# Holding the normalised input by key thirds in memory that the attention takes over

## The chip, the cores and the metric

The kernel runs on the 8 NeuronCores of one Trainium2 chip, two dies of four cores. Each core computes a quarter of the output channels of one of the two images; every core runs the same program. The time of a run is that of the slowest core, in microseconds (us). Each core has its own engines: TensorE (PE; its weight loads are shown as PEld), VectorE (DVE), ScalarE (ACT), GpSimd (POOL) and SyncE (SP), which here only issues DMAs.

## The reference, cut to what matters

Two layers are added to an input x of 2 x 48 x 48 x 768 in fp32. The first is attention over all 2304 positions of an image, with 12 heads of 64 and relative positions by row and column; the second is a Fourier mixer. The change touches only the first.

```python
qkv = (x.reshape(B, S, dim) @ qkv_w + qkv_b).reshape(B, S, 3, nh, hd)   # x is group-normalised here
attn = jnp.einsum('bqc,bkc->bqk', q * scale, k)
rel_h = jnp.einsum('bhwc,hkc->bhwk', r_q, Rh)
rel_w = jnp.einsum('bhwc,wkc->bhwk', r_q, Rw)
attn = (attn.reshape(B*nh, h, w, h, w) + rel_h[:, :, :, :, None] + rel_w[:, :, :, None, :]).reshape(B*nh, S, S)
attn = jax.nn.softmax(attn, axis=-1)
out = (attn @ v)
return out @ proj_w + proj_b
```

## The kernel before

The program has three functions, `prepare`, `attend` and `mix`, each a block of its own. Every engine runs its own list of instructions in order and waits on semaphores; at the end of a block all engines meet in a barrier. Every core computes the attention of its whole image and projects it to its own channels.

`prepare` loads x as six tiles of 128 channels by 2304 positions (L374) and normalises it. All fp32 products are made of an upper and a lower part: x is split into `xh` and `xl`, weights likewise. The positions are stored in the order of three *key thirds*: third j holds columns 16j to 16j+15 of all 48 rows. TensorE first makes queries and keys of the six pairs of heads (L532) and the logits of the relative positions (L515), and SP stores them to scratch in HBM (`qHL`, `kHL`, `relH`, `relW`). Then come the value products (L581): 36 slots of 18 matmuls, 18 tiles of 128 positions for each half of the channels. VectorE adds the bias (L800), ScalarE's queue stores the result to `vD` (L654). Among these matmuls are put guests, which `first_guests` places: 108 units of the *max pass* of pair 0, spread from slot FIRST_SLOT = 3 on. A unit multiplies 128 queries (`qa`) with a third of the keys (`ka`), both with rows for the relative positions under them (L551), and VectorE takes the maximum of each row (L779). The keys' one-hot rows are cast by VectorE in `set_hot` (L771). SP loads keys and queries for the units (L455, L458), here in six pieces with three copies of each query, one for each third.

`attend` runs over 6 pairs of heads. A pair has 90 slots: 5 chunks of 480 queries (the last 384) by 18 key tiles. In each slot TensorE makes the scores of two heads in two matmuls each (L1340 with `q0` and `k0`, L1341 with `q1` and `k1`), ScalarE takes exponentials (L1425), VectorE sums them (L1492), and two slots later TensorE multiplies them with the values (L1313). `q1` holds 113 rows: queries again, column logits, 8 rows of row logits for the present group of rows, and the negated maximum. The 8 rows are exchanged as the slots go: after the scores of a slot SP issues two loads of row logits (`load_rows`, L929) for the slot three further on. Further SP loads are queries of a later chunk (`load_q`), keys and values of the next pair (`load_kv`), and the maxima (`load_max`, L960). The key tiles come in three groups of six slots. Guests in the slots are the units of the next pair's max pass (L1237, L1460), in pair 0 from slot 6 on; POOL's queue loads their operands (`load_ka`, `load_qa`, `load_strip`), and there the loop is over halves of the queries, thirds and heads, with one copy of each query.

At the start of `attend` SP issues, in order: one-hot rows to `stage`, six key loads, the maxima, 12 loads of queries and logits, the first values; then, when VectorE has cast the one-hot rows to `k1` (L1575), one-hot rows for the max pass, the identity and the second group of keys and values. TensorE's first score waits for keys, values, queries, maxima and the cast.

Of the kernel before, what the change touches and what calls it, by code (L numbers as in the profile page):

```python
# [61 lines left out]
def natural(ap):  # L62

    return ap.rearrange("p (j h w) -> p h j w", j=KG, w=KW)

# [63 lines left out]
def unit_slot(n, u):  # L129
# [6 lines left out]
             for n in range(LAST)]  # L136
KEY_SLOT = [[18 + 10 * (s * KG + j) for j in range(KG)] for s in range(2)]
# [44 lines left out]
PIECES0 = 6  # L182
HEAD_PIECES = PIECES0 // 2
PQ = S // HEAD_PIECES
# [3 lines left out]
FIRST_SLOT = 3  # L188
# [10 lines left out]
PRODUCT_AT = {p: n for n, p in enumerate(PRODUCTS)}  # L199

# [23 lines left out]

def prepare(nc, x_d, qkv_w, qk_bias, qkv_b, ident_d, ind_d, indT_d, rev_d, hot_max_d,
            qHL, kHL, vD, relH, relW, maxD):

    with ExitStack() as ctx:
# [9 lines left out]
        sb = tensor_in(ctx, "right")  # L238
        part_max = sb("part_max", [P, 2, KT, KG])
        mx = sb("max", [P, 2, KT])  # L240
        neg = sb("negated", [KT, 2, P], F32R)
# [3 lines left out]
        ident = sb("ident", [P, P])  # L245
# [15 lines left out]
        xh = sb("xn_hi", [P, CT, S], F32R)  # L261


        with ExitStack() as raw:
            xraw = tensor_in(raw, "left")("x_raw", [P, CT, S])
        xl = sb("xn_lo", [P, CT, S], F32R)
# [11 lines left out]
        vout = sb("v_out", [P, 2, VN])  # L278

# [6 lines left out]
        sb = tensor_in(ctx, "right")  # L286
        qa = [sb(f"qa{i}", [P, KG, PQ], F32R) for i in range(2)]
        ka = sb("ka", [P, 2, S], F32R)
# [34 lines left out]
        v_stored = [sem(f"v_stored{i}") for i in range(2)]  # L323
# [6 lines left out]
        max_stored = [sem(f"max_stored{s}") for s in range(2)]  # L330
# [4 lines left out]
        QAL0 = 3  # L335
        HN = GK // 2
        UP0 = UNITS // PIECES0
# [32 lines left out]
        with nc.Block() as block:  # L370
            @block.sync
            def _(sp):
                for ct in range(CT):
                    sp.dma_start(xraw[:, ct], x_d[ct * P:(ct + 1) * P]).then_inc(x_loaded[ct], 16)  # L374
# [74 lines left out]
                def load_qa(p):  # L449
                    s, cols = p // HEAD_PIECES, slice(p % HEAD_PIECES * PQ, (p % HEAD_PIECES + 1) * PQ)  # L450
                    d = qa[p % 2].bitcast(F32)
                    for dst, src in ((d[D:D + H], every_group(relH[0, s, 0, :, cols])),
                                     (d[0:D], every_group(qHL[0, s * D:(s + 1) * D, 0, cols])),
                                     (d[D + H:P], relW[0, s, 0].rearrange("(j k) q -> k j q", j=KG)[:, :, cols])):
                        sp.dma_start(dst, src).then_inc(qa_loaded[p % 2], 16)  # L455

                for s in range(2):
                    sp.dma_start(ka.bitcast(F32)[0:D, s], kHL[0, s * D:(s + 1) * D, 0]).then_inc(ka_loaded[s], 16)  # L458
                    load_qa(s)
                for p in range(2, PIECES0):  # L460

                    sp.wait_ge(unit_done, (p - 1) * UP0)
                    load_qa(p)
                for s in range(2):
                    sp.wait_ge(guest_read, FIRST_AT["turn", s] + 1)
                    sp.dma_start(maxD[0, s].rearrange("(t p) -> t p", p=P), neg[:, s].bitcast(F32)).then_inc(max_stored[s], 16)
                for s in range(2):
                    sp.wait_ge(max_stored[s], 16)
# [8 lines left out]
            def _(pe):  # L477
# [42 lines left out]
                for n, (i, c) in enumerate(PRODUCTS):  # L520
# [6 lines left out]
                    for wp, xp in ((0, xh), (0, xl), (1, xh)):  # L527
                        for ct in range(CT):
                            if i == 0 and k < 2 * CT:
# [3 lines left out]
                                                  natural(xp[:, ct])[:, Q0[c] // W:Q0[c] // W + ROWS[c]],  # L533
# [7 lines left out]
                def unit(u):  # L541

                    s, t, j, p = u // UH, u % UH // KG, u % KG, u // UP0
                    if u % UP0 == 0:
                        pe.wait_ge(qa_loaded[p % 2], (p // 2 + 1) * (QAL0 * 16))
                    if u % UH == 0:
                        pe.wait_ge(ka_loaded[s], 16)
                        pe.wait_ge(hot_set, 2)
                    at = t * P % PQ
                    for i in range(2):  # L550
                        mm = nc.tensor.matmul(guest_bank(("unit", u))[:, i, 0:HN], qa[p % 2][:, j, at:at + P],  # L551
                                              ka[:, s, j * GK + i * HN:j * GK + (i + 1) * HN], start=True, stop=True)
# [17 lines left out]
                for m in range(VT):  # L570
                    vh, t = m // KT, m % KT
                    if t == 0:
# [6 lines left out]
                    for xp, wp in ((xh, 0), (xh, 1), (xl, 0)):  # L579
                        for ct in range(CT):  # L580
                            mm = nc.tensor.matmul(psP[m % 2][:, 0:VN], xp[:, ct, t * P:(t + 1) * P], wv[:, vh, wp, ct],  # L581
# [8 lines left out]
            def _(act):  # L590
# [10 lines left out]
                def normalise(c):  # L601
                    r0, r1 = Q0[c] // W, Q0[c] // W + ROWS[c]
                    for ct in range(CT):
                        n = c * CT + ct
                        if n >= NXN:
# [3 lines left out]
                                             natural(xraw[:, ct])[:, r0:r1], ACT.Identity,  # L609
# [42 lines left out]
                for m in range(VT):  # L652
                    act.wait_ge(v_biased, m + 1)
                    act.dma_start(vD.rearrange("(v o) p t d -> v t p o d", v=VHALVES)[m // KT, m % KT],  # L654
                                  vout[:, m % 2].rearrange("p (o d) -> p o d", d=P)).then_inc(v_stored[m % 2], 16)
                for i in range(2):
                    act.wait_ge(v_stored[i], VT // 2 * 16)

            @block.vector
            def _(dve):  # L660
# [12 lines left out]
                for ct in range(CT):  # L673
                    dve.wait_ge(x_loaded[ct], 16)
                    for g in range(NTG):
                        nc.vector.bn_stats(stats[:, ct, g], xraw[:, ct, g * TG:(g + 1) * TG]).then_inc(st_done, 1)
# [27 lines left out]
                def split_x(c):  # L704
                    r0, r1 = Q0[c] // W, Q0[c] // W + ROWS[c]
                    for ct in range(CT):
# [3 lines left out]
                        hi, lo = (natural(x[:, ct])[:, r0:r1] for x in (xh, xl))  # L710
# [62 lines left out]
                def guest(what):  # L773
                    kind, i = what
                    bank, at = guest_bank(what), FIRST_AT[what]
                    if kind == "unit":
                        s, t, j = i // UH, i % UH // KG, i % KG
# [1263 lines left out]
```

## Time and profile before

| | |
|---|---|
| median of 3 runs | 1968.8 us (1968.49 to 2115.15) |
| the profiled execution | 1966.45 us |
| its span, core 3, the slowest of 8 | 1964.6 us |
| spans of the cores | 1941.4 to 1964.6 us |
| TensorE, VectorE, ScalarE, GpSimd busy | 93%, 75%, 39%, 12% |
| moved by DMA | 241.01 MB, 123 GB/s |

The span runs from the first to the last instruction of a core; the time of the execution has a little more around it. A share of busy time is an average over the three functions, so the rows below are taken by stage. Times in rows are us from the start of the span.

### The profile page before, as it was taken

To read this page: it belongs to the slowest core of one execution; us is meant where nothing else is said; L and a number is where in the kernel's file an instruction comes from. 1 tells how busy PE (TensorE), PEld (TensorE's weight loads), DVE (VectorE), ACT (ScalarE), POOL (GpSimd) and SP (SyncE) were. 2 spreads that over 40 slices of the span, in tenths; PEclk is the share of its full clock that TensorE was granted. 3 is DMA by queue.
4 is the path that set the end of the run, shared out by engine and by line. 5 is a ranking of instruction groups with operands and counts; after the bars stand their busy time and mean duration, and the time that the engine had idled before them with its cause. 6 is when DMAs were issued, how large, how long until landed. Compare 5 with 4: busy or idle time off the path is not lost. (4 is left out here: it accounts for less than half of the span.)

```text
span 1964.6 us, 29439 instructions; the slowest of 8 cores (1941.4 to 1964.6 us)
## 1 busy us (share of the span) xinstructions
PE 1827.2 (93%) x10734; PEld 1258.5 (64%) x10734; DVE 1483.0 (75%) x1789; ACT 770.0 (39%) x1471; POOL 226.8 (12%) x383
## 2 busy tenths in 40 slices
PE   2999999899938999999999998999999998999977
PEld 1888888799914556656666565655656564566657
DVE  5866666478827989999889997899989896666624
ACT  1545553100013444444444443444444444455431
POOL 0000000000011111212121211111121112011100
PEclk9999999999969999999999999999999999999988
DMA  6355566744285763644463535354454436332123
GB/s 184 111 171 167 179 191 188 191 102 94 70 172 119 156 136 94 152 105 115 96 169 84 136 86 136 106 126 105 105 137 109 104 87 157 102 99 61 36 59 111
DMA packets 194118, 241.01 MB, mean 123 GB/s; under 512 B 28819, under 2 KB 179959, under 8 KB 192903
## 3 DMA queue, kind: packets, MB, share of 16 engines
q1 hardware_dynamic: 163992, 197.33, 39.7%
q0 software_dynamic: 15104, 34.47, 7.3%
q10 hardware_dynamic: 14880, 7.35, 1.4%
q8 instruction: 86, 1.41, 0.3%
q14 instruction: 56, 0.46, 0.1%
HBM read 170.77 MB, written 68.27 MB: 122 GB/s over the span
## 5 line engine op out<-in xcount | busy, mean ns | idle before, releaser
L1425 ACT ACTIVATE attend_prob<-attend_s 128x480 f32<-128x480 f32 (+1 forms) x1080 | 540.5, 553 | 679.4 <-PE attend_s L1341 678.4
L1460 DVE TENSOR_REDUCE attend_part_max<-attend_guest 128x1 f32<-128x768 f32 x540 | 507.2, 950 | 119.1 <-PE attend_guest L1237 117.9
L1492 DVE TENSOR_TENSOR attend_prob_sum<-attend_prob_sum,attend_prob 128x960 f32<-128x960 f32 (+1 forms) x480 | 540.7, 1126 | 32.8 <-ACT attend_prob L1425 28.4
L1313 PE MATMUL attend_sum<-attend_prob,attend_v 128*64 128x480 f32 (+1 forms) x2160 | 481.8, 568 | 0.0
L1340 PE MATMUL attend_s<-attend_q_block,attend_k_block 128*128 128x480 f32 (+1 forms) x1080 | 418.3, 387 | 66.7 <-DMA attend_v<-v_scratch 34.4
L1341 PE MATMUL attend_s<-attend_q_block,attend_k_block 113*128 113x480 f32 (+1 forms) x1080 | 407.3, 377 | 0.0
L1237 PEld LDWEIGHTS attend_guest<-attend_ka,attend_qa 128*128 128x128 f32 x1080 | 183.4, 190 | 183.9 <-issue 107.9
L1237 PE MATMUL attend_guest<-attend_ka,attend_qa 128*128 128x384 f32 x1080 | 299.9, 365 | 0.1
L1340 PEld LDWEIGHTS attend_s<-attend_q_block,attend_k_block 128*128 128x128 f32 x1080 | 206.5, 191 | 133.8 <-issue 69.5
L1313 PEld LDWEIGHTS attend_sum<-attend_prob,attend_v 128*64 128x64 f32 x2160 | 134.2, 137 | 219.9 <-issue 135.7
L1341 PEld LDWEIGHTS attend_s<-attend_q_block,attend_k_block 113*128 113x128 f32 x1080 | 207.3, 192 | 13.8
L532 PE MATMUL prepare_product<-prepare_xn_hi,prepare_w_split 128*128 128x480 f32 (+1 forms) x720 | 174.5, 384 | 3.1 <-DVE prepare_xn_hi L711 2.8
L532 PEld LDWEIGHTS prepare_product<-prepare_xn_hi,prepare_w_split 128*128 128x128 f32 x720 | 131.8, 190 | 26.5 <-DVE prepare_xn_hi L711 3.6
L779 DVE TENSOR_REDUCE prepare_part_max<-prepare_guest 128x1 f32<-128x768 f32 x108 | 102.6, 957 | 28.8 <-PE prepare_guest L551 25.2
L581 PE MATMUL prepare_product<-prepare_wv_split,prepare_xn_hi 128*128 128x384 f32 x432 | 95.4, 340 | 0.8 <-ACT prepare_k_row L628 0.8
L532 PE MATMUL prepare_product<-prepare_xn_lo,prepare_w_split 128*128 128x480 f32 (+1 forms) x360 | 91.9, 386 | 0.0
L515 PEld LDWEIGHTS prepare_guest<-prepare_q_row,prepare_rel_tables 64*48 64x48 f32 x2304 | 76.2, 128 | 23.2 <-issue 15.5
L515 PE MATMUL prepare_guest<-prepare_q_row,prepare_rel_tables 64*48 64x48 f32 x2304 | 87.9, 232 | 0.0
L741 DVE TENSOR_TENSOR prepare_column_split<-prepare_guest,prepare_column_split 48x384 fp32r<-48x384 f32 x72 | 60.7, 843 | 32.6 <-ACT prepare_column_split L642 30.8
L581 PEld LDWEIGHTS prepare_product<-prepare_wv_split,prepare_xn_hi 128*128 128x128 f32 x432 | 77.9, 191 | 1.1 <-issue 1.1
L642 ACT ACTIVATE prepare_column_split<-prepare_guest 48x384 fp32r<-48x384 f32 x72 | 59.8, 830 | 37.2 <-PE prepare_guest L515 19.9
L532 PEld LDWEIGHTS prepare_product<-prepare_xn_lo,prepare_w_split 128*128 128x128 f32 x360 | 65.4, 190 | 10.4
(149 smaller groups left out, 1247.3 us busy)
## 6 DMA issues: line engine op xcount, KB each, us to landing
attend_q_block<-row_logits_scratch SPq DMA_DIRECT2D x720, 30.0 KB
attend_k_block<-k_split_scratch SPq DMA_DIRECT2D x108, 192.0 KB, 3.9
attend_q_block<-q_split_scratch SPq DMA_DIRECT2D x48, 360.0 KB
q_split_scratch<-prepare_qk_split SPq DMA_DIRECT2D x24, 480.0 KB, 3.5
k_split_scratch<-prepare_qk_split SPq DMA_DIRECT2D x48, 240.0 KB, 3.5
attend_q_block<-q_split_scratch SPq DMA_DIRECT2D x48, 240.0 KB
row_logits_scratch<-prepare_row_split SPq DMA_DIRECT2D x72, 144.0 KB, 3.4
column_logits_scratch<-prepare_column_split SPq DMA_DIRECT2D x36, 288.0 KB, 4.7
```

What stands on the lines that cost most here:

```text
L515: mm = nc.tensor.matmul(rel_bank(n, s)[:, u * W:(u + 1) * W], rev[head, axis, H - 1 - r:2 * H - 1 - r], q[:, r] if axis == 0 else q[:, :, ...
L532: mm = nc.tensor.matmul(psP[n % 2][:, 0:QN[c]], whl[:, i % 2, wp, ct], natural(xp[:, ct])[:, Q0[c] // W:Q0[c] // W + ROWS[c]], start=k == ...
L581: mm = nc.tensor.matmul(psP[m % 2][:, 0:VN], xp[:, ct, t * P:(t + 1) * P], wv[:, vh, wp, ct], start=k == 0, stop=k == 3 * CT - 1)
L741: nc.vector.tensor_tensor(rel_split(o, g, s, 1), rel_logits(o, g, s), rel_split(o, g, s, 0).bitcast(F32), ALU.subtract).then_inc(rel_lo, 1)
L779: nc.vector.tensor_reduce(part_max[:, s, t, j:j + 1], bank[:, :, 0:HN], mybir.AxisListType.XY, ALU.max).then_inc(guest_read, 1)
L1237: mm = nc.tensor.matmul(psG[g][:, i, 0:HN], qa[s][:, t * P:(t + 1) * P], ka[n % 2][:, s, j * GK + i * HN:j * GK + (i + 1) * HN], start=Tru ...
L1313: mm = nc.tensor.matmul(psO[s * D:(s + 1) * D, 0:QN[c]], v[:, key_tile(t), s * D:(s + 1) * D], prob[:, (n * SLOTS + m) % NPB, s, 0:QN[c]], ...
L1340: nc.tensor.matmul(out, k0[:, s, keys], q0[:, s, cols], start=True, stop=False)
L1341: nc.tensor.matmul(out, k1[:, s, keys], q1[:, s, j, cols], start=False, stop=True).then_inc(scores, 1)
L1425: nc.scalar.activation(prob[:, (n * SLOTS + m) % NPB, s, 0:QN[c]], psS[(2 * m + s) % NSB][:, 0:QN[c]], ACT.Exp).then_inc(exped, 1)
L1460: nc.vector.tensor_reduce(part_max[:, half, t, j:j + 1], psG[g][:, :, 0:HN], mybir.AxisListType.XY, ALU.max).then_inc(guest_read, 1)
L1492: nc.vector.tensor_tensor(sums, sums, prob[:, buf, :, 0:QN[c]], ALU.add).then_inc(added, 1)
```

## The change

The diff does these things:

- The normalised x is kept as `[third][part][channel tile][position]` in one tile `space`, 27,648 elements a partition, so that a whole third (upper and lower part, all channels) is one stretch. It is loaded into the same place, in three pieces a partition.
- The value products run over thirds (`v_slot`): all tiles of third 0 for both channel halves, then third 1, then third 2. When a third is done, its stretch is free.
- The attention's `k0`, `k1`, `q0`, `v` and most of `q1` are views of `space`: keys in third 0, `q0` and `q1` of chunk 0 in third 1, the values across third 1 and 2. `q1` is a piece for each chunk now. `prepare` loads them, once a third is free, from within the value products.
- Pair 0's max pass goes by the scheme of the other pairs (half, third, head), with `qa` and `ka0` shared between the functions; FIRST_SLOT is 5. The one-hot rows of `ka1` are loaded by DMA from a scratch copy; those of `k1` are cast in slots 13 and 14 of the value products.
- The maximum is loaded by chunk. The ends of `prepare` no longer wait for the last stores; the readers wait.

```diff
-FIRST_SLOT = 3
+FIRST_SLOT = 5
+def v_slot(m):
+    third, vh, i = m // VSLOTS3, m % VSLOTS3 // KT3, m % KT3
+    return vh, third * KT3 + i
...
+        self.x = self.space.rearrange("p (j a c k) -> p j a c k", j=KG, a=2, c=CT)
+        self.k0 = part(0, 2 * S).rearrange("p (s k) -> p s k", s=2)
+        self.k1 = part(2 * S, 2 * S)[0:QROWS].rearrange("p (s k) -> p s k", s=2)
+        self.q0 = part(4 * S, 2 * S).rearrange("p (s k) -> p s k", s=2)
...
-                    sp.dma_start(xraw[:, ct], x_d[ct * P:(ct + 1) * P]).then_inc(x_loaded[ct], 16)
+                    sp.dma_start(xraw[ct], x_d[ct * P:(ct + 1) * P].rearrange("p (j k) -> p j k", j=KG)).then_inc(x_loaded[ct], 16)
...
+                for group in range(5):
+                    load_for_units(group)
+                    if group == 2:
+                        sp.wait_ge(v_product, VSLOTS3)
+                    if group >= 2:
+                        for step in range(KL - 1):
+                            shared.load_kv(sp, 0, group - 2, step)
+                load_for_units(5)
+                store_max(0)
+                load_for_units(6)
+                sp.wait_ge(v_product, 2 * VSLOTS3)
+                for step in range(QL // 2):
+                    shared.load_q(sp, 0, 0, step)
+                load_for_units(7)
+                for step in range(QL // 2, QL):
+                    shared.load_q(sp, 0, 0, step)
+                load_for_units(8)
+                sp.wait_ge(max_stored[0], 32)
+                shared.load_max(sp, 0, 0)
+                load_for_units(9)
+                for i in range(2):
+                    sp.wait_ge(v_stored[i], (2 * VSLOTS3 + KT3) // 2 * 16)
+                for g in range(2):
+                    shared.load_kv(sp, 0, g, KL - 1)
+                store_max(1)
...
-                for i in range(2):
-                    act.wait_ge(v_stored[i], VT // 2 * 16)
...
+                    if m in (VSLOTS3 + 1, VSLOTS3 + 2):
+                        dve.wait_ge(hot_loaded, 3 * 16)
+                        nc.vector.tensor_copy(shared.k1[D:QROWS, m - VSLOTS3 - 1], wvraw[D:QROWS].rearrange("p t n -> p (t n)")
+                                              ).then_inc(shared.hot_set, 1)
...
-                        if c == 0 and t == 10:
+                        if c == 0 and 10 <= t < 10 + QC - QC_HALF:
...
-                            load_max(sp, n, 1)
+                            load_max(sp, n, QC_HALF + t - 10)
...
-                            load_max(sp, n + 1, 0)
+                            for i in range(QC_HALF):
+                                load_max(sp, n + 1, i)
...
+                pool.wait_ge(shared.hot_stored, 16)
+                for i in range(2):
+                    pool.wait_ge(shared.v_stored[i], VT // 2 * 16)
+                    pool.wait_ge(shared.first_max_stored[i], 32)
+                for s in range(2):
+                    pool.wait_ge(scores, 2 * FIRST_KEYS[s])
                     for j in range(KG):
                         load_ka(pool, 1, s, j)
+                    pool.wait_ge(scores, 2 * FIRST_QUERIES[s])
+                    shared.load_qa(pool, 1, s, 0, qa_loaded[s])
```

What this does to the order on SP, first before, from the last store of `prepare` on (`UNCONDITIONAL_BRANCH` is the step from one block to the next; the sizes behind a load are partitions by elements):

```order
L466 DMA maximum_scratch<-prepare_negated 18x128 [waits prepare_guest_read] x2
L370 UNCONDITIONAL_BRANCH [waits prepare_max_stored1,prepare_max_stored0]
L1003 UNCONDITIONAL_BRANCH [waits barrier_Pool_Activation_PE_DVE_SP_release]
L1006 DMA attend_stage<-in_hot 49x2304
L971 DMA attend_k_block<-k_split_scratch 64x3x256 x6
L960 DMA attend_q_block<-maximum_scratch 1x3x960 x2
L954 DMA attend_q_block<-q_split_scratch 64x2x480 x2
L954 DMA attend_q_block<-q_split_scratch 64x3x480 x2
L954 DMA attend_q_block<-column_logits_scratch 16x3x480 x4
L954 DMA attend_q_block<-row_logits_scratch 8x3x480 x4
L974 DMA attend_v<-v_scratch 128x3x256
L1015 DMA attend_stage<-in_hot_max 64x2304 [waits attend_hot_set]
```

And SP in the change, from the last wait within the value products on; keys and queries have been issued by then:

```order
L338 DMA space<-maximum_scratch 1x3x480 [waits shared_first_max_stored0]
L338 DMA space<-maximum_scratch 1x3x480
L293 DMA qa<-column_logits_scratch 16x1152 [waits prepare_unit_done]
L352 DMA space<-v_scratch 128x3x256 [waits shared_v_stored1,shared_v_stored0]
L352 DMA space<-v_scratch 128x3x256
L591 DMA maximum_scratch<-prepare_negated 9x128 [waits prepare_guest_read]
L591 DMA maximum_scratch<-prepare_negated 9x128
L493 UNCONDITIONAL_BRANCH
L1079 UNCONDITIONAL_BRANCH [waits barrier_Pool_Activation_PE_DVE_SP_release]
L352 DMA space<-v_scratch 128x3x256
L332 DMA space<-row_logits_scratch 8x2x480 [waits attend_scores]
L332 DMA space<-row_logits_scratch 8x2x480
```

Of what stood behind the barrier, one value load is left there, the third group's.

VectorE at the first guests of the value products (CAST is the one-hot rows, TENSOR_REDUCE a unit's maximum), before:

```order
L800 TENSOR_TENSOR prepare_v_out<-prepare_product,prepare_v_bias 128x384 [waits prepare_v_product]
L800 TENSOR_TENSOR prepare_v_out<-prepare_product,prepare_v_bias 128x384 [waits prepare_v_stored0,prepare_v_product]
L771 CAST prepare_ka<-prepare_wv_raw 64x2304 [waits prepare_qk_stored1,prepare_qk_stored2,prepare_qk_stored0,prepare_product]
L771 CAST prepare_ka<-prepare_wv_raw 64x2304
L779 TENSOR_REDUCE prepare_part_max<-prepare_guest 128x1 [waits prepare_unit_done] x4
```

and now:

```order
L955 TENSOR_TENSOR prepare_v_out<-prepare_product,prepare_v_bias 128x384 [waits shared_v_stored1,prepare_v_product]
L955 TENSOR_TENSOR prepare_v_out<-prepare_product,prepare_v_bias 128x384 [waits shared_v_stored0,prepare_v_product]
L921 CAST ka<-prepare_wv_raw 64x2304 [waits prepare_qk_stored1,prepare_qk_stored2,prepare_qk_stored0,prepare_product]
L921 CAST ka<-prepare_wv_raw 64x2304
L929 TENSOR_REDUCE prepare_part_max<-prepare_guest 128x1 [waits prepare_unit_done] x4
```

The casts stay right ahead of the first unit's maximum and have moved with it by two slots; the bias ahead of them is that of slot 4 where it was that of slot 2.

## Rows read from the trace of the kernel before

**Rows 1.** Span and mean granted clock of the slowest core.

```profile
core 3: 1964.6 us, clock 0.976
```

**Rows 2.** Engines by stage: query/key products, value products, attention; columns in the first row.

```profile
core 3: us, PE busy (x) PEld busy (x) DVE busy (x) ACT busy (x) POOL busy (x), PEclk, DMA share, GB/s
100.00:380.00 280.00, 278.96 (x3119) 231.63 (x3119) 173.27 (x257) 122.75 (x188) 0.00 (x0) 1.00 0.61 181
380.00:540.00 160.00, 150.10 (x848) 149.10 (x846) 123.60 (x150) 0.00 (x0) 0.00 (x0) 0.97 0.42 96
800.00:1200.00 400.00, 396.52 (x1845) 241.00 (x1843) 361.83 (x391) 185.21 (x366) 74.93 (x134) 1.00 0.48 117
```

**Rows 3.** TensorE's timeline, value products; start, duration, line, operands, [idle before <- releaser].

```profile
382.92 2.24 PE L581 MATMUL prepare_product<-prepare_wv_split,prepare_xn_hi 128*128 128x384 f32 x12
...
386.04 0.69 PE L581 MATMUL prepare_product<-prepare_wv_split,prepare_xn_hi 128*128 128x384 f32 x3
394.26 0.98 PE L551 MATMUL prepare_guest<-prepare_ka,prepare_qa 128*128 128x384 f32 x2 [7.54 <-DMA prepare_qa<-column_logits_scratch]
```

**Rows 4.** VectorE's timeline there: bias of slot 2 and the casts.

```profile
386.24 0.56 DVE L800 TENSOR_TENSOR prepare_v_out<-prepare_product,prepare_v_bias 128x384 f32<-128x384 f32 x1 [2.56 <-PE prepare_product L581]
386.83 2.63 DVE L771 CAST prepare_ka<-prepare_wv_raw 64x2304 fp32r<-64x2304 f32 x2
```

**Rows 5.** The engine table for four short stretches.

```profile
15.00:20.00 5.00, 0.00 (x0) 0.00 (x0) 4.61 (x10) 0.11 (x1) 0.00 (x0) 1.00 0.99 345
386.04:394.26 8.22, 0.69 (x4) 0.39 (x4) 3.19 (x3) 0.00 (x0) 0.00 (x0) 0.66 1.03 219
394.26:399.00 4.74, 4.74 (x15) 4.74 (x16) 2.11 (x3) 0.00 (x0) 0.00 (x0) 0.51 1.06 227
604.85:610.93 6.08, 6.08 (x14) 2.40 (x14) 0.00 (x0) 1.14 (x2) 0.00 (x0) 0.53 0.84 128
```

**Rows 6.** Timeline of all engines at the boundary of the two functions.

```profile
537.35 0.96 PE L581 MATMUL prepare_product<-prepare_wv_split,prepare_xn_lo 128*128 128x384 f32 x4
...
538.35 0.56 DVE L800 TENSOR_TENSOR prepare_v_out<-prepare_product,prepare_v_bias 128x384 f32<-128x384 f32 x1 [0.44 <-PE prepare_product L581]
538.94 0.37 ACTq L654 DMA_DIRECT2D v_scratch<-prepare_v_out  x1
...
541.57 1.28 ACT L1425 ACT_TABLE_LOAD   x1 [165.11 <-PEq L370]
...
553.95 0.57 SPq L974 DMA_DIRECT2D attend_v<-v_scratch  x1
...
567.65 0.74 PE L1340 MATMUL attend_s<-attend_q_block,attend_k_block 128*128 128x480 f32 x1 [29.34 <-DMA attend_v<-v_scratch]
```

**Rows 7.** TensorE's timeline in pair 0, and one gap in pair 1.

```profile
572.72 1.95 PE L1313 MATMUL attend_sum<-attend_prob,attend_v 128*64 128x480 f32 x8
580.68 0.77 PE L1340 MATMUL attend_s<-attend_q_block,attend_k_block 128*128 128x480 f32 x1 [6.02 <-DMA attend_q_block<-row_logits_scratch]
...
587.17 0.49 PE L1340 MATMUL attend_s<-attend_q_block,attend_k_block 128*128 128x480 f32 x1
...
604.85 0.77 PE L1340 MATMUL attend_s<-attend_q_block,attend_k_block 128*128 128x480 f32 x1 [6.10 <-DMA attend_q_block<-row_logits_scratch]
...
692.20 0.56 PE L1340 MATMUL attend_s<-attend_q_block,attend_k_block 128*128 128x480 f32 x1 [2.37 <-DMA attend_q_block<-row_logits_scratch]
...
993.49 0.45 PE L1340 MATMUL attend_s<-attend_q_block,attend_k_block 128*128 128x384 f32 x1 [2.19 <-DMA attend_q_block<-row_logits_scratch]
```

**Rows 8.** POOL's first and last DMA issue for head 0 of pair 1.

```profile
569.89 3.32 POOL L993 DMA_DIRECT2D attend_ka<-k_split_scratch  x3 [28.25 <-PE attend_s L1341]
...
575.75 0.50 POOL L981 DMA_DIRECT2D attend_qa<-column_logits_scratch  x1
```

**Rows 9.** The line that loads maxima: duration of an issue, ns min/median/max.

```profile
L960 SPq DMA_DIRECT2D attend_q_block<-maximum_scratch x24: 652/692/992, 545.9 to 1666.6; - x24
```

**Rows 10.** The page's group of products on the upper part; busy us, mean ns.

```profile
L532 PE MATMUL prepare_product<-prepare_xn_hi,prepare_w_split 128*128 128x480 f32 (+1 forms) x720 | 174.5, 384 | 3.1 <-DVE prepare_xn_hi L711 2.8
```

More of the change, by code:

```diff
@@ L260, in prepare @@
         rev = sb("rel_tables", [P, 2, NREL])
[L261 to L266, printed above, removed]
+        xh, xl = ([shared.x[:, :, a, ct] for ct in range(CT)] for a in range(2))
+        xraw = [shared.xraw[:, :, 1, ct] for ct in range(CT)]
         with ExitStack() as early:
@@ L278, in prepare @@
         vout = sb("v_out", [P, 2, VN])
+        part_max = sb("part_max", [P, 2, KT, KG])
+        mx = sb("max", [P, 2, KT])
+        neg = sb("negated", [KT, 2, P], F32R)
         with ExitStack() as early:
@@ L322, in prepare @@
         v_biased = sem("v_biased")
-        v_stored = [sem(f"v_stored{i}") for i in range(2)]
+        v_stored = shared.v_stored
         qa_loaded = [sem(f"qa_loaded{i}") for i in range(2)]
@@ L329, in prepare @@
         max_set = sem("max_set")
-        max_stored = [sem(f"max_stored{s}") for s in range(2)]
+        max_stored = shared.first_max_stored
         w_view = qkv_w.rearrange("(t p) n -> p t n", p=P)
@@ L467, in _, with load_for_units @@
-                for s in range(2):
-                    sp.wait_ge(max_stored[s], 16)
+                    shared.load_qa(sp, 0, s, 0, qa_loaded[s])
+                sp.wait_ge(hot_set, 2)
+                sp.dma_start(hotD, ka.bitcast(F32)[D:P, 0]).then_inc(shared.hot_stored, 16)
+                sp.dma_start(wvraw[D:QROWS].rearrange("p t n -> p (t n)"), hot_d).then_inc(hot_loaded, 16)
+                def load_for_units(group):
+                    half, j, s, _ = unit_place(group * GU)
+                    sp.wait_ge(unit_done, (group + 1) * GU)
+                    if j + 1 < KG:
+                        shared.load_strip(sp, 0, s, half, j + 1, qa_loaded[s])
+                    elif half == 0:
+                        shared.load_qa(sp, 0, s, 1, qa_loaded[s])
@@ new lines, in store_max @@
+                def store_max(half):
+                    sp.wait_ge(guest_read, FIRST_AT["turn", half] + 1)
+                    for s in range(2):
+                        sp.dma_start(maxD[0, s].rearrange("(i t p) -> i t p", i=2, p=P)[half],
+                                     neg[s * (KT // 2):(s + 1) * (KT // 2), half].bitcast(F32)).then_inc(max_stored[half], 16)
+                for group in range(5):
[5 more added lines that the diff above has]
+                            shared.load_kv(sp, 0, group - 2, step)
@@ L541, in unit @@
                 def unit(u):
[L543 to L546, printed above, removed]
+                    half, j, s, t = unit_place(u)
+                    if t == 0:
+                        pe.wait_ge(qa_loaded[s], half * QA_ROUND + (QA_LOADS + j) * 16)
+                    if u < 2 * GU and t == 0:
                         pe.wait_ge(ka_loaded[s], 16)
                         pe.wait_ge(hot_set, 2)
-                    at = t * P % PQ
+                    at = t * P
                     for i in range(2):
-                        mm = nc.tensor.matmul(guest_bank(("unit", u))[:, i, 0:HN], qa[p % 2][:, j, at:at + P],
+                        mm = nc.tensor.matmul(guest_bank(("unit", u))[:, i, 0:HN], qa[s][:, at:at + P],
                                               ka[:, s, j * GK + i * HN:j * GK + (i + 1) * HN], start=True, stop=True)
@@ L841, in attend @@
             sb = tensor_in(early, "right")
-            stage = sb("stage", [P, S])
-            qa = [sb(f"qa{i}", [P, HALF], F32R) for i in range(2)]
-            ka = [sb(f"ka{i}", [P, 2, S], F32R) for i in range(2)]
+            sb("max_pass", [P, 2 * HALF + 2 * S], F32R)
+            ka1 = sb("ka1", [P, 2, S], F32R)
+        qa, ka = shared.qa, [shared.ka0, ka1]
         x1 = tensor_in(keep, "right")("x1", [TT, NTT, CO])
@@ L909, in attend @@
         a_view = aD[0:LAST].rearrange("o p q -> p o q")
-        def both(d, n, part):
-            return d[n, :, part].rearrange("s k q -> k s q")
         def tile_bank(tile):
@@ L1004, in _ @@
             def _(sp):
[L1006 to L1018 removed]
+                load_kv(sp, 0, 2, KL - 1)
                 def load_projection(m):
@@ L1340, in pair @@
                             nc.tensor.matmul(out, k0[:, s, keys], q0[:, s, cols], start=True, stop=False)
-                            nc.tensor.matmul(out, k1[:, s, keys], q1[:, s, j, cols], start=False, stop=True
+                            nc.tensor.matmul(out, k1[:, s, keys], q1[c][:, s, j], start=False, stop=True
                                              ).then_inc(scores, 1)
```

306 lines of the change are left out of this document (154 added, 152 removed).

## The prediction, on record before the result

> **What bounds the kernel now.** I read the spans of the cores first, then the table of engines by stage, then the timelines where the table shows a hole. Core 3 is the slowest at 1964.6 us [rows 1], and the profiled execution took 1966.45 us, 1.85 more than its span. By stage, TensorE is busy 279 of 280 us in the query/key products and 396.5 of 400 us in the middle of the attention, in both at a granted clock of 1.00, the upper level of 2.4 GHz [rows 2]. There only less TensorE work would help, and the change has none. The value products (380 to 540) are the exception: 150 busy of 160. So I looked for holes of TensorE. There are three groups.
>
> - One wait of 7.54 us in the value products before the first unit of the max pass, for its queries [rows 3]. Behind it the clock is at 0.51 for 4.74 us [rows 5].
> - 29.34 us at the boundary between preparation and attention, until the first operands land [rows 6]. The reader is to see three parts in it: the last value store is issued at 538.94, nothing starts until 541.5, and then SP issues one load after another until that of the values at 553.95, whose landing frees TensorE at 567.65.
> - Two waits of 6.02 and 6.10 us for row logits in the first slots of pair 0, with TensorE at half clock around them: its 0.40 us from matmul to matmul become 0.22 only near 587, and slot 10 takes 6.08 us at a clock of 0.53 [rows 5, 7].
>
> I cost the change as three terms for these, and two for what it adds.
>
> **Term 1, the value products.** Slots without a guest follow each other every 386.04 - 382.92 = 3.12 us [rows 3]. FIRST_SLOT goes from 3 to 5, so slot 5 begins at 386.04 + 2 x 3.12 = 392.28 and its first unit, after 3 matmuls, is wanted 0.52 us later, at 392.80. Before, 6 broadcast loads with 3 copies of each query stood ahead of it; now key and query loads are 2.36 MB for both heads where they were 3.54 MB (shapes of the loads, 4 bytes each). Head 0's operands landed by 394.26 when its part was 1.77 MB; now it is 1.18 MB, first in the queue, so at the 219 GB/s of that stretch [rows 5] 0.59 MB less is 2.7 us less: 391.6, in time. But VectorE rounds the one-hot rows only at FIRST_SLOT, behind the bias of slot 4: before, the two casts ended at 386.83 + 2.63 = 389.46, which is 3.42 us after the slot's product, and were hidden by the load [rows 3, 4]. Now they end at 392.28 + 3.42 = 395.70 and TensorE waits 2.90 us for them. That is the next thing that is late. Does the clock fall in such a gap? After a gap of 2.37 us the first matmul of 480 columns took 0.56 us, where 0.49 is the upper level's and 0.77 the lower's; after 2.19 us one of 384 columns took 0.45 [rows 7]. So the answer is near both ways, and I charge half of the fall after the long wait. That fall cost half of 4.74 us, 2.4 [rows 5], so 1.2. The two casts that set the key rows for the attention now lie in slots 13 and 14 (1.3 us each, from the same casts [rows 4]); VectorE has 123.6 busy of 160 us there [rows 2] and three guest banks ahead; I charge 0.5 us, with ends 0 and 2.6. Sum: before 7.54 + 2.37 = 9.9, after 2.9 + 1.2 + 0.5 = 4.6, saved **5.3** (ends 0 and 9.9: the units late as before, or no wait at all). Unit, product and reduce counts are the same, so all else in the stage is equal.
>
> **Term 2, the boundary.** The 21 loads that the first six slots of chunk 0 need (6 of keys, 12 of queries and logits, 2 of maxima, 1 of values) now stand in SP's order before the last unit, those of the next six slots too; the last of them is freed by the value store of slot 29, six slots (26 us: the 33 slots from 386.04 to 538.31 take 152.3 us less 9.9 of term 1, 4.3 each [rows 3, 6]) before the end. The longest of the loads that TensorE waited for took 567.65 - 553.95 = 13.7 us behind a full queue [rows 6], so they are hidden. What stays: VectorE's last bias, ScalarE's issue until 538.94 + 0.37 = 539.31, and the barrier. ScalarE's wait for the landing of the store and SP's for the maxima are gone (2.2 us, 539.3 to 541.5). TensorE ended at 538.31, so the gap becomes 1.0 plus 0.2 for the barrier, 1.2 us. Saved **28.1**. Lower end 26.1, if the 541.5 start is set by something else in the barrier.
>
> **Term 3, the first slots of pair 0.** From 567.65 to 610.93 are slots 0 to 10, 43.3 us [rows 5, 6]. At the upper clock and without waits: slots 0 to 4 worked from 567.65 to 572.72 + 1.95 = 574.67 and from 580.68 to 587.17, 13.5 us at the lower level, so 6.75; slots 5 to 9 lasted from 587.17 to 604.85 less 6.10 and 0.2, 11.4; slot 10 half of 6.08, 3.0 [rows 5, 7]. That is 21.2, so at most 22.1 us go. What remains late:
> - The Exp table load (1.28 us [rows 6]) now starts with the first matmuls; three score banks cover all but some 0.6 us.
> - Slot 6 holds the first unit of pair 1. POOL now first waits for the value and maximum stores (2.1 us or so), then issues 3 key and 3 query loads. From POOL's first issue to the end of its sixth were 569.89 to 576.25, in a full queue [rows 8]. 1.18 MB at 219 GB/s is 5.4 us [rows 5], so with half of that issue time they land 2 + 3.2 + 5.4 = 10.6 us after the start, and slot 6 would begin after 6.75 + 2 = 8.8. A wait of 2 us.
> - Row logits for slots 3 to 10: SP issues two more maximum loads at slot 0 (2 x 0.69 [rows 9]) and the queries of chunk 1 from slot 3. The 12 key loads of groups 1 and 2 (2.4 MB), which stood ahead of the rows when TensorE waited 6.02 and 6.10, are gone from this stretch. I charge 1.5 us of waits, and 2.5 us for one fall of the clock.
>
> Together 6.6, saved 22.1 - 6.6 = **15.5**, ends 3 and 22.
>
> The Trainium skill's "DMA: Bandwidth & Descriptors", under "Queues, rings and completion order", says that each DMA engine takes turns between the queues it has work for, packet by packet. By that rule SP's 0.88 MB of values and queries, which stand ahead of the row logits of slot 6, would get half of the 219 GB/s while POOL's loads move, 4.0 us more, and the sum would be 1926. The rows cannot tell the queues' shares apart; the first rival prices the collision by rows.
>
> **Term 4, added.** The maximum now comes in 2 loads for each of 5 chunks, 10 a pair where it was 4: 6 x 0.69 = 4.1 us more of SP's time a pair [rows 9], in slots 10 to 12 of chunk 0 and slot 2 of chunk 4. Behind them row loads queue, which are issued three slots (7 us) ahead. I charge 1 us over the kernel; ends 0 and 7 (1.4 us once in each of 5 pairs). **Term 5:** x is loaded in 3,072-byte pieces instead of 9,216. The load ran at 345 GB/s, the query loads with 3,072-byte pieces at 219 [rows 5]; 7.08 MB at those rates differ by up to 12 us, but the latter read scratch that had just been written while stores ran. I take 1 us.
>
> **Sum:** 5.3 + 28.1 + 15.5 - 1 - 1 = 46.9 us. Against the profiled execution 1966.45 that gives 1919.6; its own time is 2.35 below the median of the runs, 1968.8, so the forecast is 1968.8 - 46.9 = **1922 us**. All cores run the same program, so the slowest stays about the slowest.
>
> **Rivals.**
> 1. *The loads collide again in pair 0.* In the first 16 us the order now puts 2.36 MB of POOL's loads beside 0.39 MB of values and 1.4 MB of queries of chunk 1 from SP, near 260 GB/s where 219 was the rate in a full stretch [rows 5]. If TensorE again waits twice for about 6 us and runs slots 0 to 4 at the lower level (12.1 + 6.75, less 6.6 already charged), 12 us come back: 1934. For it: before, POOL issued these loads at 569.9 just ahead of the 6.02 wait [rows 7, 8]. Against: 2.4 MB of keys is gone. Chance 0.20.
> 2. *All of it is hidden,* neither casts nor units are late: 9.9 + 28.1 + 21 = 59, 1910. For it: only estimates stand in the way. Against: the casts' place in VectorE's order. Chance 0.14.
> 3. *Slower: the x operand with its new stride.* TensorE reads x in runs of 16 elements, between which it jumps, now by 36,864 bytes where it was 3,072. There are 720 product matmuls on the upper part, busy 174.5 us or 0.24 each [rows 10], and by the code half as many on the lower. From 46.9 / 1,080 = 43 ns more for each, 18%, the gain is gone; at 50 ns it is 1922 + 54 = 1976. Against: the jumps of today cost nothing visible, the stage is 99.6% busy at the upper clock [rows 2]. Chance 0.03.
> 4. *It does not do what it says:* SP hangs in one of its waits in order (units, then products, then stores) and operands land after the boundary, so that half of term 2 stays: 1936. Every wait is met slots ahead by the order. Chance 0.03.
>
> **Numbers.** 0.60 for the forecast, whose own range by the bounds is 1914 to 1930. What a measurement of this kernel can tell from no change is about 2%, 39 us, so the line lies at 1929.4. Faster by more: 0.57 of the forecast, 0.14, and 0.05 of rival 1, 0.76. Slower 0.02, the rest 0.22 within. The range reaches to rival 2 and past rival 1: 1910 to 1936.
>
> **What would show it.** The gap at the boundary near 1.2 us; a wait in slot 5 of the value products that ends with a CAST and not a load; slot 10 of pair 0 some 25 us after the first score; the query/key stage unchanged in length. It is wrong if the first score comes over 5 us after the last value matmul, or if the products start over 5 us later.

## The result, and the profile after

The changed kernel took 1939.24 us (median of 4 runs, 1935.62 to 1944.8) where the kernel before took 1968.64 beside it: a ratio of 0.9863, 95% interval 0.9843 to 0.9883. It gains 29 us where 46.9 were forecast, lies outside the range of 1910 to 1936, and the gain of 1.4% is within the 2% that I had drawn as the line. In some executions the cores of one die, or of both, show a lower granted clock and take some per cent longer; ratios and stages here are of the others alone, while a median can hold both. The profiled execution took 1935.62 us; its slowest core:

```profile
core 7: 1933.6 us, clock 0.982
```

I cut every profile at the same marks of TensorE (first product, first and last value product, first score of each pair) and took the mean of the eight cores, so that no single core decides. The forecast terms were read from core 3 alone, which matters below. "Again" is a second set of the changed kernel (below).

```
stage, us                    before  changed  again   forecast   measured (changed, again)
start to first product         43.9     44.4   44.2      +1        +0.5   +0.3
query/key products            332.3    335.7  332.3       0        +3.4    0.0
value products                160.9    159.8  159.6      -5.3      -1.1   -1.3
gap at the boundary            28.5      1.7    1.7     -28.1     -26.8  -26.8
pair 0                        231.4    223.2  222.9     -15.5      -8.2   -8.5
  its chunk 0                  57.9     44.5   44.0                -13.4  -13.9
  its chunk 2                  48.6     52.3   52.6                 +3.7   +4.0
pairs 1 to 5                 1046.4   1049.0 1050.5      +1        +2.6   +4.1
what follows                  106.8    107.7  107.2       0        +0.9   +0.4
sum                          1950.2   1921.5 1918.4     -46.9     -28.7  -31.8
```

Two of the forecast terms came about half or less, and pair 0 and the later pairs hold costs that had no term, or a small one.

The boundary, TensorE and ScalarE of core 7 (answers [rows 6]; start, duration, line, [idle before <- releaser]):

```profile
541.74 0.95 PE L733 MATMUL prepare_product<-prepare_wv_split,space 128*128 128x384 f32 x4
...
543.32 0.37 ACTq L806 DMA_DIRECT2D v_scratch<-prepare_v_out  x1
...
544.14 1.28 ACT L1515 ACT_TABLE_LOAD   x1 [161.92 <-PEq L493]
...
544.36 0.46 PE L1431 MATMUL attend_s<-space 128*128 128x480 f32 x1 [1.67 <-PEq L493]
```

The reader is to see that no DMA stands behind the last wait: 29.34 us have become 1.67, which are the last bias addition, the last store's issue and the barrier. The value products, all engines (answers [rows 3, 4]):

```profile
401.44 1.02 DVE L955 TENSOR_TENSOR prepare_v_out<-prepare_product,prepare_v_bias 128x384 f32<-128x384 f32 x2 [7.55 <-DMA v_scratch<-prepare_v_out]
...
402.14 0.85 PE L733 MATMUL prepare_product<-prepare_wv_split,space 128*128 128x384 f32 x3 [3.94 <-DVE prepare_v_out L955]
402.49 2.63 DVE L921 CAST ka<-prepare_wv_raw 64x2304 fp32r<-64x2304 f32 x2
...
405.27 0.98 PE L703 MATMUL prepare_guest<-ka,qa 128*128 128x384 f32 x2 [2.27 <-DVE ka L921]
```

The wait for the cast is there, 2.27 us. Ahead of it stands one that I had not foreseen: TensorE waits 3.94 us for a bias addition, and VectorE for the landing of an earlier value store, 7.55 us: the store of slot 1, issued at 389.47, lands 11.9 us later. On the eight cores the two waits of TensorE are 2.64 to 3.94 us and 1.86 to 2.38 us. From issue to landing the stores of the value tiles take, in the kernel before (core 3) and in the changed one (core 7):

```profile
DMA to landing us min/median/max: 2.1/2.1/16.2
```

```profile
DMA to landing us min/median/max: 2.1/2.1/11.9
```

The longest is that of slot 1 in both. Then waits of TensorE in slots 42 to 53 of pair 0, where [rows 7] showed those at its start:

```profile
655.86 0.49 PE L1431 MATMUL attend_s<-space 128*128 128x480 f32 x1 [2.19 <-DMA space<-row_logits_scratch]
...
670.97 0.48 PE L1431 MATMUL attend_s<-space 128*128 128x480 f32 x1 [1.50 <-DMA space<-row_logits_scratch]
675.66 0.49 PE L1431 MATMUL attend_s<-space 128*128 128x480 f32 x1 [0.89 <-DMA space<-row_logits_scratch]
681.87 0.48 PE L1431 MATMUL attend_s<-space 128*128 128x480 f32 x1 [1.16 <-DMA space<-row_logits_scratch]
```

Slot 48 begins at 670.97. Just ahead of it, and of the last two waits, POOL issues a load that its timeline of before does not have in this pair:

```profile
669.55 0.51 POOL L1184 DMA_DIRECT2D attend_ka<-one_hot_scratch  x1 [3.94 <-PE attend_s L1432]
```

Last the engine table (columns as in [rows 2]) for two stretches of the query/key products:

```profile
60.00:80.00 20.00, 20.00 (x85) 17.57 (x84) 18.88 (x39) 13.24 (x21) 0.00 (x0) 0.86 0.35 113
100.00:380.00 280.00, 280.00 (x3099) 233.68 (x3098) 173.25 (x258) 122.54 (x189) 0.00 (x0) 0.97 0.61 180
```

TensorE has no hole in either, but the granted clock is 0.86 and 0.97 where [rows 2] had 1.00. In the records it is 0.81 in stretches of 6 to 24 us: one near 60 us on all cores, two more after 312 us on cores 4 to 7 alone, and a last one of 6 us on cores 6 and 7.

### The profile page after: what moved, and what is told of

Same layout as the page of the kernel before. It is cut to its first block and busy times, and to the rows that moved or that the text cites. A ratio compares the mean times of both kernels' runs of the same rounds, so it can differ in the third digit from the quotient of the medians.

```text
span 1933.6 us, 29473 instructions; the slowest of 8 cores (1914.1 to 1933.6 us)
## 1 busy us (share of the span) xinstructions
PE 1829.2 (95%) x10734; PEld 1260.2 (65%) x10734; DVE 1475.2 (76%) x1785; ACT 768.4 (40%) x1471; POOL 225.9 (12%) x385
## 5 line engine op out<-in xcount | busy, mean ns | idle before, releaser
L1400 PE MATMUL attend_sum<-attend_prob,space 128*64 128x480 f32 (+1 forms) x2160 | 479.4, 565 | 0.0
L1431 PE MATMUL attend_s<-space 128*128 128x480 f32 (+1 forms) x1080 | 417.0, 386 | 35.3 <-DMA space<-row_logits_scratch 20.2
L1432 PE MATMUL attend_s<-space 113*128 113x480 f32 x864 | 331.4, 384 | 0.0
L1400 PEld LDWEIGHTS attend_sum<-attend_prob,space 128*64 128x64 f32 x2160 | 133.6, 137 | 218.7 <-issue 134.2
L1431 PEld LDWEIGHTS attend_s<-space 128*128 128x128 f32 x1080 | 204.7, 190 | 107.5 <-issue 39.0
L684 PE MATMUL prepare_product<-space,prepare_w_split 128*128 128x480 f32 (+1 forms) x1080 | 258.3, 392 | 2.9 <-DVE space L861 2.9
L684 PEld LDWEIGHTS prepare_product<-space,prepare_w_split 128*128 128x128 f32 x1080 | 204.3, 197 | 35.1 <-DVE space L861 3.6
L1321 PE MATMUL attend_guest<-ka,qa 128*128 128x384 f32 x648 | 178.8, 363 | 0.0
L1432 PEld LDWEIGHTS attend_s<-space 113*128 113x128 f32 x864 | 164.6, 191 | 12.9
L733 PE MATMUL prepare_product<-prepare_wv_split,space 128*128 128x384 f32 x648 | 131.8, 338 | 4.7 <-DVE prepare_v_out L955 3.9
```

The source lines that it names most:

```text
L684: mm = nc.tensor.matmul(psP[n % 2][:, 0:QN[c]], whl[:, i % 2, wp, ct], by_rows(xp[ct])[:, Q0[c] // W:Q0[c] // W + ROWS[c]], start=k == 0, ...
L733: mm = nc.tensor.matmul(psP[m % 2][:, 0:VN], xp[ct][:, t // KI, t % KI * P:(t % KI + 1) * P], wv[:, vh, wp, ct], start=k == 0, stop=k == 3 ...
L1321: mm = nc.tensor.matmul(psG[g][:, i, 0:HN], qa[s][:, t * P:(t + 1) * P], ka[key_buffer(n)][:, s, j * GK + i * HN:j * GK + (i + 1) * HN], s ...
L1400: mm = nc.tensor.matmul(psO[s * D:(s + 1) * D, 0:QN[c]], v[:, v_tile(t), s * D:(s + 1) * D], prob[:, (n * SLOTS + m) % NPB, s, 0:QN[c]], s ...
L1431: nc.tensor.matmul(out, k0[:, s, keys], q0[:, s, cols], start=True, stop=False)
L1432: nc.tensor.matmul(out, k1[:, s, keys], q1[c][:, s, j], start=False, stop=True).then_inc(scores, 1)
```

## Experiments

Each kernel is compared by its ratio to the kernel before on the same chip, and by the stages of its profile. The ratios of the single edits have intervals that meet that of the changed kernel, so by time alone none of them is told from it; what each is worth is read from the stages.

**Input layout alone.** The kernel before with the input by thirds:

```diff
+        xs = sb("xn_parts", [P, 2 * CT * S], F32R).rearrange("p (j a c k) -> p j a c k", j=KG, a=2, c=CT)
+        xh, xl = ([xs[:, :, a, ct] for ct in range(CT)] for a in range(2))
-                    sp.dma_start(xraw[:, ct], x_d[ct * P:(ct + 1) * P])...
+                    sp.dma_start(xraw[ct], x_d[ct * P:(ct + 1) * P].rearrange("p (j k) -> p j k", j=KG))...
```

> Kernel before with only the layout of the input changed: kept by key thirds, upper and lower part side by side, as in the changed kernel. Theory A, the layout is what took 3.4 us more in the query/key products: granted clock at 0.81 in short stretches there, stage 336 us on the mean of the cores instead of 332.3, about 1972 us. Theory B, these stretches are a state of the run and not of the layout: stage 332 to 333, 1969. The load of the input in pieces of 3,072 bytes starts the products 0.5 us later in both; the prediction had 1 with an end at 12.

Ratio 0.9991 (0.9969 to 1.0012). Products 332.6 us, first product at 45.0 instead of 43.9, everything else within 0.6 us but the tail (+1.0). Its slowest core in the middle of the products, and the group of products (answers [rows 10]; it holds both parts here, 0.234 us each where the upper part alone had 0.242):

```profile
100.00:380.00 280.00, 279.24 (x3120) 232.24 (x3115) 173.63 (x258) 122.57 (x188) 0.00 (x0) 1.00 0.60 180
...
L531 PE MATMUL prepare_product<-prepare_xn_parts,prepare_w_split 128*128 128x480 f32 (+1 forms) x1080 | 252.4, 385 | 2.9 <-DVE prepare_xn_parts L710 2.9
```

The new stride costs nothing (rival 3 falls), the load in 3,072-byte pieces about 1 us, and the 0.81 is not there: theory B.

**The changed kernel again,** no edit.

> The changed kernel once more, as it is. Theory B of the input's layout: the stretches at a granted clock of 0.81 in the query/key products belonged to that one execution: the stage takes 332 to 334 us on the mean of the cores, not 335.7, and no such stretch is in the profile. Theory A: they come back at about the same places. In the other stages it repeats what was seen: value stage 159 to 161, pair 0 222 to 224 with chunk 2 at 52, pair 5 at 217.

Median 1941.63 us, ratio 0.9878 (0.9815 to 0.9941). Slowest core, the same two stretches:

```profile
60.00:80.00 20.00, 20.00 (x93) 17.12 (x92) 19.21 (x39) 13.89 (x22) 0.00 (x0) 1.00 0.34 113
100.00:380.00 280.00, 279.24 (x3122) 232.23 (x3121) 173.94 (x258) 122.69 (x189) 0.00 (x0) 1.00 0.61 181
```

Products 332.3 us, as before the change. None of the seven experiments' profiles, all with the new layout, has a 0.81 stretch. So the 3.4 us belong to one execution; the other stages repeat within 1.5 us.

**One-hot loads later.**

```diff
+HOT_SLOT = [69, 72]
-                                if n == 0 and j == 0:
+                        if n == 0 and m == HOT_SLOT[s]:
                                     load_hot(s)
```

> Changed kernel with POOL's two loads of the one-hot rows (590 KB each, into the second key buffer of the max pass) moved from slots 18 and 48 of pair 0 to slots 69 and 72, where nothing is loaded for this pair. Theory, missed term: they are what lengthened chunk 2 of pair 0 from 48.6 to 52.3 us. Chunk 2 goes back to about 48.6, chunk 3 and 4 gain at most 1 us, the kernel takes 3 to 4 us less than the changed one, about 1936 where that took 1939. Rival, the chunk is longer because the row loads now meet POOL's key loads at another phase: chunk 2 stays at 52, the time at 1939.

Ratio 0.9833 (0.981 to 0.9856). Chunk 2 of pair 0 takes 48.2 us (52.3, 52.6 again, 48.6 before), its slots 48 to 53 take 14.3 instead of 18.1 to 18.4, chunk 3 stays at 43.0, chunk 4 at 38.5. TensorE's waits in chunk 2 of core 7, first of the changed kernel again, then of this one:

```profile
PE attend_s L1431 <- DMA space<-row_logits_scratch: 4.8, 4, 1.9
```

```profile
PE attend_s L1432 <- DMA space<-row_logits_scratch: 2.9, 3, 1.4
```

So 4 us of pair 0 were two DMAs of 590 KB in the wrong slots. Chunk 1, which holds slot 18, takes 44.4 us instead of 45.1 and 45.3. What is left of waits before slot 48 (slots 42 to 47 last 19.0 us where the same slots of pairs 1 to 4 last 13.8) the kernel before has too, with 19.4.

**Casts early.**

```diff
+CAST_SLOT = 3
-                    if m == FIRST_SLOT:
+                    if m == CAST_SLOT:
                         set_hot()
```

> Changed kernel with the two casts of the one-hot key rows done at slot 3 of the value products, as before the change, while the first unit stays in slot 5. Theory, the prediction's term 1 with a second wait it did not see: the wait of 2.27 us that ended with the cast goes, the wait of 3.94 us for the bias addition, which itself waits for the landing of a value store, stays: value stage 2 us shorter, 1937. Rival, units would have been late for their loads anyway: the first unit then waits some 2 us for key or query operands and the stage keeps its 159.8 us.

Ratio 0.9868 (0.9846 to 0.9889). Value stage 157.4 us, 2.3 less than the changed kernel's two profiles (159.7). Core 7:

```profile
PE prepare_product L734 <- DVE prepare_v_out L956: 2.9, 1, 2.9
```

The cast's wait is gone, no unit waits for its loads, the wait behind the store stays (2.51 to 4.31 us on cores 1 to 7; on core 0 it is one wait of 6.06 us for VectorE's row maximum, so that this core gains nothing). Its time does not fall: pairs 1 to 3 take 631.3 us in this profile against 625.3 and 626.1 of the changed kernel, mostly on cores 1, 3 and 7, with no edit there. Why they do stays open.

**Head 1 late.**

```diff
                 for s in range(2):
+                    if s:
+                        sp.wait_ge(v_product, 5)
                     sp.dma_start(ka.bitcast(F32)[0:D, s], ...
```

> Changed kernel in which SP issues the key and query operands of head 1 only when five value products are done (they are wanted in slot 7). Theory, the value store of an early slot landed late because it queued behind 2.36 MB of loads: with 1.18 MB ahead of it the wait of 3.94 us falls to 0 to 1, the wait for the cast stays at 2 to 3, the stage is 3 to 4 us shorter, 1936. Rival, the stores are late behind head 0's loads or the last split stores alone: the wait stays over 3 us and the time at 1939; or head 1's units get late by 2 us or more and the time is unchanged too.

Ratio 0.9845 (0.9822 to 0.9869). Value stage 155.8 us, 3.9 less. What core 7 still waits for:

```profile
PE prepare_guest L706 <- DVE ka L924: 2.9, 1, 2.9
```

With half of the loads behind the stores the 3.94 us are gone whole: the store of slot 1 lands 6.4 us after its issue where it took 11.9. The cast costs 2.9 us on every core, the figure of term 1 to the tenth.

**Maximum loads joined.**

```diff
-        for s in range(2):
-            sp.dma_start(self.q1[c].bitcast(F32)[QROWS - 1:QROWS, s], every_group(self.maxD[n, s:s + 1, ...
+        rows = every_group(self.maxD[n, :, Q0[c]:Q0[c] + QN[c]]).rearrange("(a s) j q -> a s j q", a=1)
+        sp.dma_start(self.q1[c].bitcast(F32)[QROWS - 1:QROWS], rows)...
```

> Changed kernel with the maximum loads of the two heads of a chunk joined in one load: 5 loads a pair instead of 10. Theory, term 4 was sized too small: SP issues 10 maximum loads a pair and the row loads behind them come late, 1 us in pair 3 and 2.3 in pair 5 (slots 6 to 17 there, 27.6 us where the kernel before had 24.8). If one joined load costs SP 0.7 us, pair 5 falls from 217 to about 215 and pair 3 by up to 1, 2 to 3 us in all. Rivals: a joined load costs SP as much as the two (1.3 us), or the rows are late for another reason (their phase against the loads of the projection): pair 5 stays at 217.

Ratio 0.9799 (0.9736 to 0.9861). The line of SP in the changed kernel, and here (answers [rows 9]; issue in ns, min/median/max):

```profile
L338 SPq DMA_DIRECT2D space<-maximum_scratch x48: 617/668/759, 507.0 to 1632.4; - x48
```

```profile
L338 SPq DMA_DIRECT2D space<-maximum_scratch x24: 621/649/708, 497.2 to 1615.4; - x24
```

A load for two heads costs SP what a load for one did. Pair 5 falls from 217.3 (mean of the two) to 215.5, of it slots 12 to 17 from 14.1 to 12.3, where the kernel before had 12.2; pair 3 from 208.6 to 207.5; and the first six slots of pair 0 from 15.6 to 13.9: there the two loads at slot 0 push the row loads. Pair 2 is 2 us longer in this profile, and 3 us in that of the casts, and in neither of the changed kernel; I leave that open. Over all stages this profile is 4.7 us shorter than the changed kernel again.

**All four edits together.**

> Changed kernel with four edits together: one-hot loads of POOL in slots 69 and 72 of pair 0, casts at slot 3, head 1's operands after five value products, maximum loads joined. If the terms are independent: value stage 152 to 154 us (no wait for casts or a store), pair 0 at 219, pairs 3 and 5 together 2 to 3 us less; against the changed kernel 7 + 4 + 2.5 = 13 us less, a ratio of about 0.977 to the kernel before. If they are not: the first unit in slot 5 waits for head 0's loads in place of the casts, the value stage stays at 156, the ratio at 0.980.

Median 1912.33 us, ratio **0.9709** (0.9665 to 0.9752): faster than the kernel before by more than 2%, and its interval lies below that of the changed kernel. Stages: value products 151.6, pair 0 216.7, pairs 1 to 5 1047.7, sum 1901.8, 16.6 less than the changed kernel again; 13 were expected. Core 7, value products of the changed kernel and here:

```profile
382.40:542.70 160.30, 153.39 (x866) 152.03 (x866) 125.49 (x153) 0.00 (x0) 0.00 (x0) 0.98 0.47 118
```

```profile
374.00:526.00 152.00, 150.92 (x866) 150.27 (x866) 125.58 (x154) 0.14 (x1) 0.00 (x0) 1.00 0.49 125
```

The waits are gone, and with them the stretch at half clock, which the casts alone left on all eight cores and head 1 alone on five: 2.3 and 3.9 us alone, 8.1 together. The stage takes 151.6 us on each of the eight cores.

## Why the prediction was wrong, step by step

**Term 1, values: forecast -5.3, measured -1.1 and -1.3. The main miss.** The wait for the casts was right (2.27, and 2.9 once nothing else stood there), so was the landing of head 0's operands in time. The step that failed is "all else in the stage is equal". In the kernel before VectorE's bias additions could wait for value stores during the 7.54 us in which TensorE stood still anyway. The store of slot 1 was late there too: it landed 16.2 us after its issue on core 3, and TensorE did not wait for it. With the operand wait gone it is what comes last: it queued behind 2.36 MB of loads and took 11.9 us, which cost TensorE 3.94 us on core 7 and 3.4 on the mean. Its landing should have been asked for in the sentence on "what is late next"; I asked only for the casts. The clock was at half for 6.8 us on every core; TensorE worked for some 4.9 of them, so it lost 2.4 us, as much as before the change, where I had charged 1.2. On the mean of the cores the waits were 6.6 us before (7.54 was core 3) and are 5.5 now: that 1.1 is the whole gain. Against the forecast the store costs 3.4, the clock 1.2 and the reading from core 3 0.9 us, while the cast's wait is 0.7 shorter than charged and the 0.5 for slots 13 and 14 did not come. Both waits taken away, the stage is 9.3 us shorter than before the change, near the 9.9 of the upper end.

**Term 2, boundary: -28.1 against -26.8.** The mechanism was right and nearly the size: all loads are hidden, rival 4 falls. The gap is 1.7, not 1.2: from the end of the last store's issue (543.32 + 0.37 = 543.69) to the first score (544.36) go 0.7 us where I had 0.2 for the barrier. The gap before averaged 28.5, 0.8 less than on the core from which I read it.

**Term 3, first slots of pair 0: chunk 0 -13.4 and -13.9, forecast -15.5, but the pair only -8.2 and -8.5.** For the slots it speaks of it was near. Slot 10 started 26.3 and 23.7 us after the first score on core 7, 25.7 and 25.3 on the mean, forecast some 25; the slots before it had taken 37.2 us on core 3, from which I read the sum, and 35.6 on the mean, so 1.6 us of the gain forecast were that core's. The unit's wait of 2 us did not come; more row waits did (3.0 us in two waits on core 7, 1.5 charged), and joining the maximum loads gave 1.7 of them back. What failed is that I ended the sum at slot 10. POOL's two loads of one-hot rows in slots 18 and 48, new in this pair, were in the diff and in no term; they took 4 us in chunk 2, as their move shows. Each DMA of the diff, with its slot, should have been set against what is already late there. Another 1 us in chunk 4 (38.4 and 38.0 against 37.4) has no cause shown. Rival 1, the collision, put at the start of the pair at 12 us, did not come there; one of its kind came in chunk 2, with other loads. Slots 0 to 9 took 25.7 and 25.3 us on the mean, where my sum has 24.8; joining the maximum loads brings them to 23.7, so part of the row loads' lateness was SP's issues. By the turns of the queues that I quoted from the Trainium skill, "DMA: Bandwidth & Descriptors", "Queues, rings and completion order", they would have taken 4 us more than my sum, so the trace gives that penalty no support here.

**Term 4, maximum loads: charged 1, measured 4.6.** Mechanism right, size wrong. Joining them gives back 1.7 in pair 0, 1.1 in pair 3 and 1.8 in pair 5, 4.6 us, inside the ends of 0 to 7; with the rest of that profile, pair 2 among it, the whole is 4.7. A part of SP's time is left in it, since 5 joined loads are still one more than the 4 of the kernel before. I had three slots of cover for row loads, and did not ask what SP issues there already: in pair 5 the projection's loads stand in the same slots, and behind the maximum loads of slots 10 to 12 TensorE waits 2.9 us for rows on core 7, 1.6 with them joined.

**Term 5, input: charged 1, measured 0.3 to 1.1.** The size was about right, and rival 3, a cost of the new stride, did not come.

**Not in the sum:** 3.4 us of granted clock at 0.81 in the profiled execution. It was not seen again, so it explains 3 us of that profile and nothing of the change.

The ledger, from the forecast of -46.9 to the -31.8 of the second profile, 15.1 us: values 4.0, boundary 1.3, pair 0 7.0, pairs 1 to 5 3.1, tail 0.4, less 0.7 at the start. With the causes of the first, third and fourth taken away the kernel is at -48.4 on the mean of the cores (1901.8 against 1950.2). That the figure is near -46.9 confirms no sum, since it has also lost the wait for the casts and the fall of the clock, 4.1 us that the forecast had charged. Rival 2, all hidden, had 0.14 and would be 1910; it needed four further edits. The range was too narrow upward: it held one collision, but not two unlisted costs at once.

## What to carry to other kernels

When a wait is removed, list everything that finished unseen in its shadow (stores above all) and give each its landing time under the new queue: the next of them takes the place of the wait. Price each DMA of a diff by its slot, even if it is "only" a constant, and look at whether that slot already has waits. A serial issuer with small loads is a resource: one load for both heads costs it the same 0.65 us as one for one head.

## What the runs showed of the hardware

- A granted clock of 0.81, between the two levels of the other stretches: on all cores once near 60 us for 15 us, on cores 4 to 7 alone twice more, for 12 and 24 us, and on cores 6 and 7 a last time for 6 us; in 1 profile of the 2 of the same program, and in none of the other kernels. The row has TensorE busy 20.00 of 20.00 us at 0.86, so no wait within it brought it on. What causes it stays open.
- Half clock, in the value products. After two waits within 5.8 to 7.1 us (2.64 to 3.94 and 1.83 to 2.38 us in both profiles of the changed kernel) it lasted 6.8 us on every core. After the one wait that head 1 late leaves, 2.88 us on all eight cores, it lasted 0 us on three cores, 3.4 on four and 6.8 on one. With all four edits there is no such wait, and no core shows it.
- A store of a value tile (128x384) lands 2.1 us after its issue in the median. The store of slot 1, issued among the loads for the first units, took 16.2 us where these were 3.54 MB (kernel before, core 3), 11.9 where they were 2.36 (changed kernel, core 7) and 6.4 where half of them came later (head 1 late, core 7).
